# Expert 7's gather tiles placed between two scatters, and its stages run by halves

### Which function is being tuned?

```python
route_prob = jax.nn.softmax(xf @ Ws + bs, axis=-1).T
route_vals, routes = jax.lax.top_k(route_prob, k)          # k = N / E = 512
xin = xf[routes]
h = jax.nn.gelu(jnp.einsum('ekd,edf->ekf', xin, W1) + b1[:, None, :])
out = jnp.einsum('ekf,efd->ekd', h, W2) + b2[:, None, :]
out = out * route_vals[..., None]
final = jnp.zeros((N, D)).at[routes.reshape(-1)].add(out.reshape(-1, D))
```

### Which lines change?

Expert 7 has gather tiles 0 to 3. Tile 0 stays ahead of expert 4's scatter and tile 1 ahead of expert 5's; tiles 2 and 3 go behind expert 5's scatter, ahead of expert 6's. Expert 7's gates, transposes in, copies, first product and gelu are split into two halves of 256 rows, like its later stages; the second half has its transposes in behind the second product of the first half. The instructions of expert 6 are the same, written out in the order in which they now stand between those of expert 7.

```diff
@@ -579,10 +579,28 @@
             expert_mid(1)
             with act.Fori(1, E // 2 - 1) as i:
                 pair(2 * i, True)
-            pair(E - 2, False)
-
+
+            def last_in(i):
+                act.wait_ge(s["xg_t_done"], E + i)
+                nc.scalar.activation(xin_t[:, half_cols(i)], down_half[i], ACT.Copy).then_inc(s["xin_ready"], 1)
+
+            def last_gelu(i):
+                for f in range(FC):
+                    act.wait_ge(s["w1_done"], FC * (E - 1 + i) + f + 1)
+                    nc.scalar.activation(hid[1][:, f, half_cols(i)], s_ps[:, f, half_cols(i)], ACT.Gelu_apprx_tanh,
+                                         bias=b1_sb[:, E - 1:E, f:f + 1].rearrange("p a b -> p (a b)")
+                                         ).then_inc(s["hid_ready"], 1)
+
+            gelu(E - 2, 0)
+            last_in(0)
+            expert_mid(E - 2)
+            act.wait_ge(s["w2_done"], E - 2)
+            last_gelu(0)
             act.wait_ge(s["yo_done"], E - 1)
             for i in range(2):
+                if i == 1:
+                    last_in(1)
+                    last_gelu(1)
                 act.wait_ge(s["w2_done"], E + i)
                 nc.scalar.activation(y_t[:, half_cols(i)], down_half[i], ACT.Identity, bias=b2_sb[:, E - 1:E]
                                      ).then_inc(s["y_t_ready"], 1)
@@ -783,8 +801,9 @@
             gather(6, slice(2, CC))
             gather(7, slice(0, 1))
             scatter(4)
-            gather(7, slice(1, CC))
+            gather(7, slice(1, CC // 2))
             scatter(5)
+            gather(7, slice(CC // 2, CC))
             scatter(6)
 
             for i in range(2):
@@ -1354,10 +1373,23 @@
             gates(2, 0, 1)
             with dve.Fori(1, E // 2 - 1) as i:
                 pair(2 * i, i, True)
-            pair(E - 2, E // 2 - 1, False)
+
+            def last_gates(i):
+                at = half_tiles(i)
+                for c in range(CC)[at]:
+                    dve.wait_ge(gathered[1][c], 16 * (E // 2))
+                dve.wait_ge(s["ysc_ready"], E - 2)
+                nc.vector.tensor_tensor(gate[1][:, at, :], rows[1][:, at, D:2 * D],
+                                        rows[1][:, at, 2 * D + E - 1:2 * D + E].to_broadcast([P, CC // 2, D]), ALU.mult
+                                        ).then_inc(s["gate_ready"], 1)
+
+            expert_out(E - 3, 1)
+            last_gates(0)
+            expert_out(E - 2, 0)
+            last_gates(1)
 
             out_indices(E - 1, 1)
-            dve.wait_ge(s["gate_ready"], E)
+            dve.wait_ge(s["gate_ready"], E + 1)
             for i in range(2):
                 dve.wait_ge(s["yo_done"], E + i)
                 at = half_tiles(i)
@@ -1711,16 +1743,43 @@
             down(1, 1)
             with pe.Fori(1, E // 2 - 1) as i:
                 pair(2 * i, i, True)
-            pair(E - 2, E // 2 - 1, False)
-
-            for i in range(2):
+
+            def last_rows_t(i):
+                for c in range(CC)[half_tiles(i)]:
+                    pe.wait_ge(gathered[1][c], 16 * (E // 2))
+                    hold(pe)
+                    ins = nc.tensor.transpose(down_half[i][:, (c % 2) * P:(c % 2 + 1) * P], rows[1][:, c, 0:D], ident)
+                ins.then_inc(s["xg_t_done"], 1)
+
+            def last_up(i):
                 for f in range(FC):
-                    pe.wait_ge(s["hid_ready"], FC * (E - 1) + f + 1)
+                    if i == 0:
+                        if f == 1:
+                            rows_out(E - 2)
+                    pe.wait_ge(s["hid_ready"], FC * (E - 2 + i) + f + 1)
+                    if f == 0:
+                        pe.wait_ge(ew_in[1], 32 * (E // 2))
+                        pe.wait_ge(s["xin_ready"], E + i)
+                    mm(s_ps[:, f, half_cols(i)], w1_sb[1][:, f * P:(f + 1) * P], xin_t[:, half_cols(i)],
+                       start=True, stop=True).then_inc(s["w1_done"], 1)
+
+            def last_down(i):
+                for f in range(FC):
+                    pe.wait_ge(s["hid_ready"], FC * (E - 1 + i) + f + 1)
                     ins = mm(down_half[i], w2_sb[1][:, f * D:(f + 1) * D], hid[1][:, f, half_cols(i)],
                              start=f == 0, stop=f == FC - 1)
-                    if i == 1 and f == FC // 2:
-                        last_rows_out(0)
                 ins.then_inc(s["w2_done"], 1)
+
+            up(E - 2, 0, E // 2 - 1)
+            pe.wait_ge(s["xin_ready"], E - 1)
+            last_rows_t(0)
+            down(E - 2, 0)
+            last_up(0)
+            last_down(0)
+            last_rows_t(1)
+            last_up(1)
+            last_rows_out(0)
+            last_down(1)
             last_rows_out(1)
 
 
```

### What did one profiled run look like?

One profiled execution on the slowest core, in us unless ns is written; L12 is line 12 of the kernel. 1 busy time (PEld: TensorE's weight loads), 2 busy tenths in 40 slices (PEclk: granted clock), 3 DMA queues, 4 the chain that ended last, 5 costly groups with the idle time before them and its releaser, 6 DMA issues.

```text
span 448.3 us, 8443 instructions
## 1 busy us (share of the span) xinstructions
PE 334.7 (75%) x2939; PEld 118.8 (26%) x2939; DVE 271.8 (61%) x828; ACT 284.2 (63%) x332; POOL 192.7 (43%) x194
## 2 busy tenths in 40 slices
PE   2489999999998999999999993200129998197840
PEld 2222223222222222232232221000026554043320
DVE  5629487669668677776785277699885554041100
ACT  5379999999998999999999991000005444033210
POOL 6728235236146144342351032000045788888664
PEclk9979999999999999999999996555557999589885
DMA  5642323042061160340430102400012565355322
GB/s 144 143 193 82 110 66 103 26 142 74 26 194 47 50 165 28 91 123 5 132 85 3 62 11 74 138 4 1 0 36 74 149 143 102 60 98 104 47 23 23
DMA packets 40880, 35.67 MB, mean 80 GB/s; under 512 B 4444, under 2 KB 38524, under 8 KB 40708
## 3 DMA queue, kind: packets, MB, share of 16 engines
q1 hardware_dynamic: 33540, 28.00, 21.7%
q0 software_dynamic: 6144, 6.43, 8.6%
q10 hardware_dynamic: 1152, 0.66, 0.6%
HBM read 13.79 MB, written 8.54 MB: 50 GB/s over the span
## 4 chain that ended last, share of the span: by engine, by line
PE 34%; DVE 20%; POOL 16%; issue 12%; ACT 9%; DMA 6%; DVEq 1%; POOLq 1%; SPq 0%; ACTq 0%
PE acc L1487 16%; PE acc L1473 9%; ACT probs L514 8%; POOL out L768 8%; PE acc L1376 5%; POOL qk_aug L754 5%; DVE qk_aug L1187 4%; DMA out<-qk_aug,idx_out 3%; DVE xhat L804 1%; DVE nn L941 1%; PE acc L1381 1%; PE acc L1655 1%; DVE st L809 1%; DVE pv_sb L927 1%; POOL rs L615 1%
## 5 line engine op out<-in xcount | busy, mean ns | idle before, releaser
L514 ACT ACTIVATE probs<-acc 128x1024 f32<-128x1024 f32 x256 | 238.5, 1072 | 14.0 <-PE acc L1473 13.5
L1487 PE MATMUL acc<-probs,v_aug 128*32 128x512 f32 x1024 | 136.4, 605 | 5.1 <-DVE pv_sb L927 4.2
L1473 PE MATMUL acc<-qk_aug 64*128 64x512 bf16 x512 | 81.1, 386 | 8.5 <-DMA qk_aug<-k_part 7.4
L754 POOL DMA_INDIRECT qk_aug<-h_rows,idx_in x32 | 33.0, 1030 | 64.2 <-issue 59.4
L768 POOL DMA_INDIRECT out<-qk_aug,idx_out x32 | 51.8, 1618 | 14.5 <-issue 9.2
L927 DVE STREAM_TRANSPOSE pv_sb<-acc 128x512 f32<-128x512 f32 x32 | 22.6, 706 | 25.7 <-PE acc L1487 25.6
L1473 PEld LDWEIGHTS acc<-qk_aug 64*128 64x128 bf16 x512 | 17.0, 94 | 76.5 <-ACT probs L514 59.2
L1487 PEld LDWEIGHTS acc<-probs,v_aug 128*32 128x32 f32 x1024 | 20.2, 108 | 55.8 <-issue 33.2
L561 ACT ACTIVATE qk_aug<-acc 128x256 f32<-128x256 f32 x2 | 0.8, 384 | 51.4 <-PE acc L1648 51.4
L633 POOL CAST q_part<-qf 128x512 bf16<-128x512 f32 x7 | 4.3, 611 | 66.3 <-DVE qf L836 66.3
L1663 PE MATMUL acc<-probs,qk_aug 128*128 128x512 f32 x56 | 28.8, 661 | 0.0
(11 more groups left out here) (192 smaller groups left out, 514.2 us busy)
## 6 DMA issues: line engine op xcount, KB each, us to landing
qk_aug<-q_part SPq DMA_DIRECT2D x48, 128.0 KB, 2.5
qk_aug<-k_part SPq DMA_DIRECT2D x45, 128.0 KB, 2.7
h_rows<-h2e SPq DMA_DIRECT2D x8, 528.0 KB, 3.0
qk_aug<-in_w SPq DMA_DIRECT2D x16, 256.0 KB, 3.6
x_in_sb<-in_x SPq DMA_DIRECT2D x8, 256.0 KB, 2.7
mod_b<-mod_rows SPq DMA_DIRECT2D x1, 2048.0 KB, 7.1
out<-x SPq DMA_DIRECT2D x8, 256.0 KB, 2.4
qk_aug<-h_rows,idx_in POOLq DMA_INDIRECT x32, 2.9
```

Of the source, the lines that this page charges most:

```text
L514: nc.scalar.activation(probs[u % 4][:, 2 * half:2 * half + 2, :], pairs[(2 * g + half) % PAIRS], ACT.Exp).then_inc(s["exp_done"], 1)
L754: nc.gpsimd.indirect_dma_start(rows[q][:, c, :], None, h2_dram[:, :], bass.IndirectOffsetOnAxis(ap=idx_in[q][:, c:c + 1], axis=0)).then_in ...
L1473: ins = mm(pairs[pair % PAIRS][:, side, :], side_rows(k_aug[b.par], side, hp, slice(kt * P, (kt + 1) * P)), side_rows(q_aug[b.par], side, ...
L1487: ins = mm(pv_bank[32 * j:32 * j + VC, :], v_aug[b.par][:, kt, hg * HG + j, :], probs[u % 4][:, j, :], start=kt == 0, stop=kt == T - 1, sk ...
```

### What were the times without the change?

| engine | busy us | share of the span |
|---|---|---|
| PE (TensorE) | 334.7 | 75% |
| ACT (ScalarE) | 284.2 | 63% |
| DVE (VectorE) | 271.8 | 61% |
| POOL (GpSimd) | 192.7 | 43% |

### What was predicted before the run?

GpSimd's queue of indirect transfers was taken to set the end. Scatter 5 wins 1.48 us, of which 1.27 us are left at scatter 6: 451.41 - 1.27 = 450.1 us, between 449.2 and 451.4 us.

### Faster or slower?

The kernel needs nearly the same time, 0.31% less.

The changed kernel takes 449.85 us (448.68 to 451.05, 15 runs) where the kernel before takes 451.30 us (449.58 to 452.54, 15 runs): a ratio of 0.9969, interval 0.9955 to 0.9982, or 1.4 us less.

The account below looks back on a forecast made before the run.

Parts of the forecast that it names:

- expected gain of 1.27 us: On GpSimd's queue, scatter 6 starts at 424.55 instead of 425.82 us, and the kernel's end comes 1.27 us sooner.
- scatter 5 starts 1.48 us earlier: Between scatters 4 and 5 on GpSimd: two gathers fewer let scatter 5 start at 414.05 instead of 415.53 us.
- the stages by halves stay off the path: Expert 7's halves: the second half's rows land near 427 us, eleven microseconds before their scatter at about 438 us.
- The two gathers in the hole: In GpSimd's 2.69 us wait before scatter 6: two gathers with gaps take 2.60 us, scatter 6 starts 0.30 us later.
- The way to slower: Expert 7's second half takes 14.3 us from rows to product, its scatter starts about 2 us later: 453.4 us; slower 0.08.

### Why was the prediction right in its number and wrong in its account?

Scatter 4, 5, 6 below stand for the scatters of experts 4, 5 and 6. The main cause of the gain is that running expert 7's stages in two halves lets expert 6's second product go ahead of the transposes of expert 7's last two tiles. The halves with the old order of gathers took 450.34 and 450.37 us on two chips (ratios 0.9977 and 0.9980 to the kernel before), and the kernel before with nothing but that product moved ahead of the transposes took 450.47 us (0.9976). In the means of all runs the three are 0.9 to 1.0 us below the kernel before, and the whole change is 1.4 us below it. The new order of the gathers adds only about 0.4 us (449.98 against 450.37 us on the same chip), and the spread of the runs does not separate this from nothing.

- **The number.** 450.1 us were forecast, with a range of 449.2 to 451.4 us; 449.85 us were measured. The expected gain of 1.27 us and the measured 1.4 us lie close together, but they are not the same microseconds: the forecast took all of it from the new order, which gave about 0.4 us, and nothing from the halves, which gave 0.9 to 1.0 us. That the sum came out is luck.
- **The step "scatter 5 starts 1.48 us earlier" failed.** With two gathers fewer between scatters 4 and 5, it let scatter 5 wait only for the landing of scatter 4 (the arrival of its last rows), and took that to last as long as scatter 5's, 3.3 us from the start of the issue. In both traces of the whole change scatter 4's last tile took 4.4 and 4.9 us, because the load of expert 7's weights was issued 0.5 and 0.2 us behind it; scatter 5 started 11.01 and 11.49 us behind scatter 4, against 11.40 us before: 0.39 us won and 0.09 us lost. Both were long executions (451.05 and 450.90 us), so how much the short ones win there is open. Where the load came sooner, ahead of scatter 4's last tile, as in the run with the new order on whole tiles, scatter 5 started 10.04 us behind, a gain of 1.36 us: the sum was nearly right for that case. With the load held back until scatter 4 had landed, it was 9.95 us, and the kernel took 449.17 us, 1.2 us below the halves alone; that points to the load without proving its share of the time. In the old order three gathers hid the slow landing: with the halves alone a last tile that took 4.4 us left scatter 5 at 11.40 us.
- **The step "the stages by halves stay off the path" was right for expert 7 and missed expert 6.** Expert 7's second half was ready at 437.12 us and its scatter tiles began at 440.30 us. But the prediction had no term for expert 6's product, which scatter 6 needs too. In the trace it read, that product was ready at 424.45 us and the landing that released the scatter came at 424.92 us: 0.47 us apart. A second trace had some 0.3 us. Of 24 runs of the kernel before on one chip, 12 took over 451.5 us; with the product moved ahead none of 12 did, and none of 24 with the halves alone. That scatter 6 waits for the product in the long runs is inferred from this; no such run was traced. That the product's time varies is seen in its eight matmuls, which took 4.87 and 5.04 us in the two traces of the kernel before, and 6.30 us with the new order on whole tiles.
- **A smaller term that was not in the sum.** Expert 7's gates over 512 columns ran beside scatter 5's second tile, which took 1.94 us; with halved gates ahead of it it took 1.57 us. That is 0.37 us, visible in the stretch from scatter 4's first tile to scatter 7's last (36.57 against 37.09 us). It is not the main cause: with the product moved ahead and the gates left as they were, that tile took 1.93 us and the kernel 450.47 us all the same.
- **The two gathers in the hole went as forecast.** In the wait between scatters 5 and 6 they and their gaps take 2.6 us, and scatter 6 starts 2.9 us behind the end of scatter 5's last issue. With the wait for landings taken away, the new order won nothing: 446.75 against 445.73 us. So the order lives off that wait, as the prediction said.
- **The way to slower did not come.** The prediction feared that the second half of expert 7 takes 14.3 us from its last tile to its product; it took 8.6 us. The real danger was the new order without the halves: 460.89 us, since expert 6's product then stands behind expert 7's late rows.

The Trainium skill, "DMA: Bandwidth & Descriptors", section "Issuing engines are not separate DMA queues", says that transfers issued from different engines run on the same 16 DMA engines and interleave. The traces agree that they share the engines: a scatter tile of GpSimd's issued just ahead of the two weight loads of SyncE lands in 4.3 to 4.9 us, and most others in 3.2 to 3.5 us.

### What carries over to other kernels?

A hole in a queue that is filled with work from ahead of it can open again ahead of it: work out what the moved work was hiding there, and from which event each landing is delayed. A wait that one trace shows ended by one thing 0.3 to 0.5 us after another was ready may be ended by the other in the next execution: runs that fall into two groups are a sign of it, and moving the second thing ahead is the test. When a change has two parts, time each alone, as the part made only to allow the other may be the one that pays.

### What did the runs show of the hardware?

- An indirect scatter tile of 128 rows mostly lands in 3.2 to 3.5 us after the start of its issue; the one issued 0.2 to 0.6 us ahead of two loads of 256 KB by another engine's queue takes 4.3 to 4.9 us. In one trace the engines were seen to carry the weights alone for 1.0 us of that (100.0% of their time). Three other tiles, all of scatter 5, took 4.3 to 4.5 us without a load just behind them; why was not tested.
- From scatter 4 on the issue of such a tile on GpSimd takes 1.55 to 1.63 us, but 1.93 to 1.95 us where VectorE had begun 0.2 us ahead of it to multiply two 128x512 f32 operands in SBUF (1.94 in the kernel before, 1.95 in its second trace, 1.93 with expert 6's product first; 1.57 with the gates out of its way). It took 1.80 us where a product of 128x256 had begun 0.07 us ahead of it (416.44 and 416.51 us after the change), and 1.57 us where such a product began 0.53 us behind it (415.96 and 415.43 us, with the load held back). The Trainium skill, "SBUF — State Buffer", section "Who interferes with whom", says that a VectorE instruction with two SBUF inputs contends with a GpSimd instruction that reads SBUF. The first rows agree, with 0.37 us a tile; the last one shows no cost.
- The same eight matmuls of an expert's second product took 3.69 us in a stretch at a granted clock of 1.00 (2.4 GHz) and 4.9 to 6.3 us in stretches partly at the lower level (1.2 GHz), at a mean of 0.60 to 0.79. Expert 5's took 3.69 us in one trace, behind idle gaps of 0.48 and 0.99 us, and 5.39 us in another, behind gaps of 1.15 and 1.02 us; the difference is larger than the 0.47 us by which expert 6's product was in time.
